# Two residual additions moved into PSUM by identity products

**Trace summary.** The page is one execution under the profiler, slowest core; times in us unless marked ns, Lnnn a source line. Parts: engine busy times, 40 slices in busy tenths (PEclk is TensorE's granted clock), DMA queues, the critical chain, the costliest instruction groups (busy, mean ns, idle before and its releaser), DMA issues.

```text
span 354.5 us, 4198 instructions
## 1 busy us (share of the span) xinstructions
PE 342.9 (97%) x1593; PEld 216.0 (61%) x1598; DVE 179.8 (51%) x538; ACT 67.5 (19%) x157; POOL 38.4 (11%) x63
## 2 busy tenths in 40 slices
PE   7899999999999999989999999999999999999997
PEld 3455756565656666546555655574546598966754
DVE  4946254766647384666763735433752501163431
ACT  2002111010101111002110421022313412073120
POOL 4900000020000000232031000040221100000000
PEclk9999999999999999999999999999999999999999
DMA  7999999998882859999999476675561610000001
GB/s 264 438 385 431 428 427 420 420 370 346 305 324 90 326 210 360 418 379 382 397 426 321 198 265 257 239 285 171 239 258 36 257 55 0 2 0 3 0 0 44
DMA packets 10502, 90.18 MB, mean 254 GB/s; under 512 B 2170, under 2 KB 2823, under 8 KB 6387
## 3 DMA queue, kind: packets, MB, share of 16 engines
q1 hardware_dynamic: 8238, 84.91, 60.7%
q0 software_dynamic: 848, 3.61, 2.9%
q10 hardware_dynamic: 1396, 1.40, 1.2%
HBM read 89.53 MB, written 0.39 MB: 254 GB/s over the span
## 4 chain that ended last, share of the span: by engine, by line
PE 78%; DVE 11%; DMA 6%; issue 1%; SPq 1%; ACT 1%; POOL 1%; DVEq 0%
PE ps L1536 13%; PE ps L1502 11%; PE ps L1481 7%; PE ps L1909 7%; DMA avec<-in_gat_a 6%; PE ps L1728 5%; PE ps L1709 4%; PE ps L1524 2%; PE ps L1821 2%; PE ps L1602 2%; PE ps L2021 2%; PE ps L1980 2%; PE ps L2041 2%; PE ps L1413 1%; DVE ring L881 1%
## 5 line engine op out<-in xcount | busy, mean ns | idle before, releaser
L1502 PE MATMUL ps<-ring,xT 128*128 128x512 f32 (+1 forms) x168 | 56.8, 486 | 1.1 <-DMA ring<-in_gat_w 1.1
L1536 PE MATMUL ps<-ring,h 128*128 128x512 f32 (+1 forms) x168 | 55.6, 486 | 0.0
L1536 PEld LDWEIGHTS ps<-ring,h 128*128 128x128 f32 x168 | 31.2, 190 | 21.9 <-issue 20.1
L1502 PEld LDWEIGHTS ps<-ring,xT 128*128 128x128 f32 x168 | 30.9, 192 | 20.3 <-issue 16.6
L789 DVE CUSTOM_DVE_ANT_0 g<-h,avec 128x768 f32<-128x768 f32 x8 | 7.7, 958 | 36.4 <-ACT h L496 17.9
L496 ACT ACTIVATE h<-ps 128x768 f32<-128x768 f32 (+6 forms) x24 | 13.8, 576 | 60.8 <-PE ps L1502 16.2
L1481 PE MATMUL ps<-ring,xT 128*128 128x512 f32 (+1 forms) x72 | 24.1, 488 | 0.1
L881 DVE TENSOR_SCALAR ring<-ring,idxb,ewb 128x128 bf16<-128x128 bf16 x99 | 22.5, 306 | 0.0
L1481 PEld LDWEIGHTS ps<-ring,xT 128*128 128x128 f32 x72 | 13.4, 190 | 9.3 <-issue 8.4
L1413 PE MATMUL ps<-shiftm 128*128 128x512 bf16 x51 | 15.7, 431 | 3.3 <-POOL shiftm L388 2.1
L382 POOL TENSOR_TENSOR rstd<-var,mhalf 128x1 f32<-128x1 f32 x8 | 4.6, 578 | 122.3 <-DVE var L1366 53.4
(11 more groups left out here) (411 smaller groups left out, 495.8 us busy)
## 6 DMA issues: line engine op xcount, KB each, us to landing
ring<-in_gat_w SPq DMA_DIRECT2D x15, 2304.0 KB, 12.4
avec<-in_gat_a SPq DMA_DIRECT2D x9, 768.0 KB, 10.2
ring<-in_l_w SPq DMA_DIRECT2D x3, 2304.0 KB, 16.0
ring<-in_gat_w SPq DMA_DIRECT2D x6, 384.0 KB, 6.5
ring<-in_l_w SPq DMA_DIRECT2D x2, 1152.0 KB, 12.9
ring<-in_l1f_w1a SPq DMA_DIRECT2D x1, 2304.0 KB, 12.9
ring<-in_l1f_w1b SPq DMA_DIRECT2D x1, 2304.0 KB, 10.9
ring<-in_l1f_w2a SPq DMA_DIRECT2D x1, 2304.0 KB, 13.7
```

The source lines that it names most:

```text
L1502: last = mm(ps[:, at + lo:at + hi], xT[:, c, :], w[:, c, lo:hi], start=(c == 0), stop=(c == C - 1))
L1536: last = mm(ps[:, 4 * WIN + lo:4 * WIN + hi], h2[:, par * D + c * P:par * D + (c + 1) * P], w[:, c, lo:hi], start=(n == 0 and c == 0), sto ...
```

**Old kernel.**

| what | us |
|---|---|
| time, median of three (lowest, highest) | 355.47 (354.43, 356.34) |
| the profiled execution's own time | 356.56 |
| its span in the profile | 354.5 |
| TensorE matmuls busy | 342.9 (97%) |
| VectorE busy | 179.8 (51%) |
| ScalarE busy | 67.5 (19%) |
| GpSimd busy | 38.4 (11%) |
| granted TensorE clock, mean | 1.0 of full |
| the attention product (L1613, four matmuls, 512 and 256 wide, float32) | 1.56 |
| share of TensorE and of VectorE in the chain that ended last | 78%, 11% |

**Task.**

```python
x = x + gat_layer2(elu(gat_layer1(layernorm(x)))) + b      # 8 heads of 768, then one head of 768
# the second layer's attention, for node i: softmax over its edges of leaky_relu(a_s.h[src] + a_d.h[i]), times h
x = x + ffn0(layernorm(x))   # 8 experts of 48, the top two mixed by softmax, gelu; plus a green-function term per node
xn = layernorm(x)            # (x - mean) / sqrt(var + 1e-5), what the next graph layer reads
```

**Change tried.** Where `add_residual` had VectorE add the base in front of the statistics, TensorE now multiplies the base by the identity into the same PSUM region, and the product accumulates on top (`start=False`). VectorE's `measure` takes the statistics straight from PSUM, and ScalarE's `residual_rows` copies each part from PSUM into `x` once it has been measured; the centring and the normalising wait for the copies. In TensorE's program four edge sums move behind the attention product (11 and 8 in place of 15 and 4), 9 fill-in matmuls there become 2, and in the FFN four and two fill-in matmuls give their places to the two identity products.

```diff
--- before.py
+++ after.py
@@ -571,6 +571,13 @@
             head_exp(8)
             head_attnT(8, 0)
 
+            def residual_rows(k, at):
+
+                for n, (lo, hi) in enumerate(HALVES):
+                    act.wait_ge(s("measured"), 2 * k - 1 + n)
+                    copy(x[:, lo:hi], ps[:, at + lo:at + hi]).then_inc(s(("x_part", "residual")[n]), 1)
+
+            residual_rows(1, 0)
 
             part_T(2)
             act.wait_ge(s("top_shifted"), 1)
@@ -581,6 +588,7 @@
             copy(h1[:, H0:2 * H0], ps[:, 4 * WIN:4 * WIN + H0]).then_inc(s("hidT"), 1)
             act.wait_ge(s("l2_ps"), 1)
             copy(wuT, bank(6, C * (DOWN + 1))).then_inc(s("l2_copied"), 1)
+            residual_rows(2, WIN)
             act.wait_ge(s("l2_ps"), 2)
             copy(up_first, bank(0, HID2, 0, DOWN + 1)).then_inc(s("l2_copied"), 1)
 
@@ -731,18 +739,22 @@
                 nc.vector.tensor_scalar(var[:], mv[:, 1:2], LN_EPS, None, ALU.add).then_inc(s("var_ready"), 1)
                 dve.wait_ge(s("rstd_ready"), k)
 
-            def normalise(k, dst, src, signal):
+            def normalise(k, dst, src, signal, copied=None):
 
                 whiten(k)
-                for lo, hi in ((0, D // 2), (D // 2, D)):
+                for n, (lo, hi) in enumerate(((0, D // 2), (D // 2, D))):
+                    if copied is not None:
+                        dve.wait_ge(s(("x_part", "residual")[n]), copied)
                     nc.vector.tensor_scalar(dst[:, lo:hi], src[:, lo:hi], mv[:, 0:1], rstd[:], ALU.subtract, ALU.mult) \
                         .then_inc(s(signal), 1)
 
-            def centre(k):
+            def centre(k, copied=None):
 
                 link(nc.vector.bn_aggr(mv[:], stats[:].rearrange("p a b -> p (a b)")))
                 nc.vector.tensor_scalar(var[:], mv[:, 1:2], LN_EPS, None, ALU.add).then_inc(s("var_ready"), 1)
-                for lo, hi in ((0, D // 2), (D // 2, D)):
+                for n, (lo, hi) in enumerate(((0, D // 2), (D // 2, D))):
+                    if copied is not None:
+                        dve.wait_ge(s(("x_part", "residual")[n]), copied)
                     nc.vector.tensor_scalar(xn[:, lo:hi], x[:, lo:hi], mv[:, 0:1], None, ALU.subtract) \
                         .then_inc(s("xn_ready"), 1)
 
@@ -937,11 +949,17 @@
                         dve.wait_ge(s("residual"), k)
                     statistics(n, x)
 
-            dve.wait_ge(S["xb_ready"], 1)
-            add_residual(1, 0, xb)
-
-
-            centre(2)
+            def measure(k, at):
+
+                for n, (lo, hi) in enumerate(HALVES):
+                    dve.wait_ge(s("rows_ps"), 2 * k - 1 + n)
+                    nc.vector.bn_stats(stats[:, n, :], ps[:, at + lo:at + hi]).then_inc(s("measured"), 1)
+                dve.wait_ge(s("measured"), 2 * k)
+
+            measure(1, 0)
+
+
+            centre(2, copied=1)
             part_T(2)
 
             def grouped(v, groups, n):
@@ -1112,10 +1130,10 @@
             link(nc.vector.tensor_tensor(adj2T[:], adj2T[:], bank(3, P, 2 * P), ALU.add))
             link(nc.vector.tensor_tensor(adj2T[:], adj2T[:], bank(3, P, 3 * P), ALU.add))
             degrees(1, adj2T)
-            add_residual(2, WIN, x)
-
-
-            normalise(3, xn, x, "xn_ready")
+            measure(2, WIN)
+
+
+            normalise(3, xn, x, "xn_ready", copied=2)
             part_T(3)
             half_adjacency(1, adj2T)
             dve.wait_ge(S["xb_ready"], 2)
@@ -1605,15 +1623,18 @@
             sum_edges(range(6, 14))
 
             score_row(8, 0)
-            sum_edges(range(14, 29))
+            pe.wait_ge(S["xb_ready"], 1)
+            for lo, hi in HALVES:
+                mm(ps[:, lo:hi], ident, xb[:, lo:hi], start=True, stop=False)
+            sum_edges(range(14, 25))
             turn_attention(8)
             wait(pe, "attnT_ready", 9)
             wait(pe, "h_rows", 9)
             for lo, hi in HALVES:
-                mm(ps[:, lo:hi], attnT[:, 0, :], h1[:, lo:hi], start=True, stop=True).then_inc(s("rows_ps"), 1)
-
-            sum_edges(range(29, EC)).then_inc(s("edges_summed"), 1)
-            warm_until(9, "var_ready", 2)
+                mm(ps[:, lo:hi], attnT[:, 0, :], h1[:, lo:hi], start=False, stop=True).then_inc(s("rows_ps"), 1)
+
+            sum_edges(range(25, EC)).then_inc(s("edges_summed"), 1)
+            warm_until(2, "var_ready", 2)
             stay_warm(1)
             transpose_rows(xn, "xn_ready", in_halves(2))
             wait_unit(pe, U_L0)
@@ -1646,20 +1667,21 @@
             shift_green(2)
             hidden_first(5).then_inc(s("hid_mm"), 1)
             shift_green(3)
-            stay_warm(4, 1)
+            pe.wait_ge(s("residual"), 1)
+            mm(ps[:, WIN:2 * WIN], ident, x[:, 0:WIN], start=True, stop=False)
             shift_green(4)
             pe.wait_ge(s("hid_scaled"), 1)
             for c in range(3):
                 last = tr(ps[:, 4 * WIN + c * P:4 * WIN + (c + 1) * P], h1[:, c * P:(c + 1) * P], ident)
             last.then_inc(s("hid_ps"), 1)
-            stay_warm(2, 1)
+            mm(ps[:, 2 * WIN:WIN + D], ident, x[:, WIN:D], start=True, stop=False)
             shift_green(5)
             pe.wait_ge(s("hidT"), 1)
             w = unit(U_L0, "l0_w2", "p (c n) -> p c n", c=3)
             for c in range(3):
                 for lo, hi in HALVES:
                     last = mm(ps[:, WIN + lo:WIN + hi], h1[:, H0 + c * P:H0 + (c + 1) * P], w[:, c, lo:hi],
-                              start=(c == 0), stop=False)
+                              start=False, stop=False)
                 if c == 0:
                     shift_green(6)
             last.then_inc(s("l0_weights_used"), 1)
```

**Estimate beforehand.** The prediction took TensorE, with fill-in matmuls in its queue, to bound or nearly bound both places. Gains of 0.85 + 0.2, about 1.05 us of 355.47, gave 354.4 us, range 353.4 to 355.7.

**After the run.** About level: a run takes 0.43% less time than it did.

The changed kernel takes 354.06 us, the median of 18 runs (353.4 to 354.84), beside 355.32 us (354.43 to 356.34) for the kernel before in 18 runs. The ratio is 0.9957 with a 95% interval of 0.9946 to 0.9968, that is 1.1 to 1.9 us less. The profiled execution took 354.58 us, and its span is 352.8 us. A second measurement of the same kernel, further down, gave 354.16 beside 355.41 us, ratio 0.9962 (0.9949 to 0.9976).

The account below looks back on a forecast made before the run.

Parts of the forecast that it names:

- 0.85 + 0.2: Forecast gains: 0.85 us at the end of the attention, about 0.2 us at the end of the FFN.
- VectorE's saving: End of the attention: two additions, 0.69 and 0.41 us, leave VectorE, so rows are centred about 1.1 us earlier.
- The term: Behind the attention product, TensorE's eight sums and three fill-ins end near 160.0, after the rows; 0.85 us gained, not 1.1.
- The identity products: Attention's softmax wait: products of about 1.5 us just fit, using 0.81 us of waiting and about 0.7 from four sums.
- The FFN end: VectorE frees 1.1 us, but up-projection and three fill-ins end near 183.2 on TensorE; only about 0.2 us comes through.
- ScalarE's copies: End of the attention: the copies run beside the second statistics and the aggregation of the statistics; no separate cost given.
- The strongest way to the other side: Edge sums end 0.65 us later, delaying weight loads, and identity products overrun the softmax, outweighing the saving: 356.2 us.
- the three cases: Whole kernel: faster by over 0.5%, chance 0.14; within 0.5%, 0.80; slower by over 0.5%, 0.06.

**Why the prediction was right, and where its sizes were off.**

The main cause of the outcome: with the residual added in PSUM, VectorE no longer adds ahead of its statistics, and TensorE's row transposes at the end of the attention start 3.34 us after the attention product in place of 4.25, the gate's product 4.29 in place of 5.25; at the end of the first FFN the stretch up to the next layer's product fell from 7.12 to 6.87 us. That is 0.96 + 0.25 = 1.21 us in the traces, and 355.32 became 354.06 us (ratio 0.9957, 0.9946 to 0.9968; measured again, 0.9962). Forecast were 0.85 + 0.2 and 354.4 us.

**VectorE's saving.** Two additions, 0.69 and 0.41 us, were counted as 1.1 us. VectorE began to centre 2.54 us behind the product's start in place of 3.78, 1.24 us less. Right in kind, a little small: the two statistics now also run back to back, 1.03 us for both, and the first starts 1.16 us behind the product's start in place of 1.23. The statistics are no slower from PSUM, 0.700 us for 512 columns beside 0.694 from SBUF.

**What bounded the two ends before.** The prediction began with TensorE's fill-ins bounding, or nearly bounding, both places. Nearly was right, bounding was not. In the kernel before the tenth fill-in stands behind a wait for VectorE's variance, and the weight loads for it and for the transposes waited 0.27 and 0.23 us for VectorE; at the FFN the aggregation's weight load waited 0.40 us for VectorE's rows. With the edge sums and fill-ins arranged as in the changed kernel, the wait for the softmax filled, and the additions still on VectorE, the transposes came at 4.26 us as before. It did no harm to the sum, as the prediction compared the end of TensorE's queue before with its end after, and the first of these nearly coincided with the true limit: four edge sums and ten fill-ins back to back would have ended 4.20 us behind the product (an estimate: the sums begin at 1.39 us and take 0.65, a fill-in 0.216), where the transposes began at 4.25.

**What bounds it after.** That TensorE's queue would hold back part of VectorE's gain was right. Seven more fill-ins delayed the transposes by 1.52 us and undid the whole gain (355.9 beside 355.6 us); without the three that are left they start at 3.01 us, so the queue keeps 0.33 us of 1.24. The term was mis-sized in two ways that nearly cancel, and that is luck. It counted nine fill-ins, the recorded ones, going to three, although the program has ten, so that seven go and not six. And it priced one at 0.23 us, 2.11 us over nine, although these 2.11 us hold the whole duration of the last; traces with one, two and three of them show 0.39, 0.59 and 0.81 us, about 0.21 for each further one, and the seven measured 0.217 each. Seven at 0.217 us less 0.65 us of edge sums make 0.87, where the prediction's own rows give 0.80 and it wrote 0.85; 0.91 came to the transposes and 0.96 to the gate.

**The identity products.** They were said to fit just into the wait for the softmax. They did: the attention is turned 3.57 us after the scores' row in both kernels. There was more room than was thought: with all fifteen edge sums left in that wait beside the products, the attention product came only 0.26 us later, and the gate's product no later at all (8.54 us behind the scores' row in place of 8.56, one execution). What the prediction missed is what they do there beside the addition. With the four edge sums moved away and nothing in their place TensorE waited 1.46 us, the granted clock fell to its lower level behind it, the attention product took 2.31 us in place of 1.56 in the trace, ten of twelve executions showed a mean clock of 0.995 or less, and the kernel took 356.67 us, slower than before. With six fill-ins in the wait, in one execution, the clock stayed at full and the product at 1.56 us. So the products take the place that some other work would have had to fill.

**The FFN end.** That only 0.2 us of VectorE's saving would come through, as the up-projection and three fill-ins stand in front of the aggregation, was right in mechanism and near in size: 0.14 us at the start of the aggregation and 0.25 us at the next layer's product. Without those three fill-ins the stretch falls to 6.32 us. Alone, this half could not be seen in the time: two measurements gave ratios of 1.001 (0.9996 to 1.0024) and 1.0005 (0.9988 to 1.0021), both slightly above 1, with the traces 0.25 us shorter. In both, about a quarter of a microsecond more than in the kernel before lies outside the profiled span (2.17 and 2.13 us of time beside the span, before 1.94 and 1.86); what causes it is open. With both halves changed it is not there (1.83 and 1.81 us).

**ScalarE's copies.** They were taken to run beside VectorE's second statistics and the aggregation of the statistics, off the path. They do, with almost nothing to spare: the first copy lands 2.50 us behind the product, and VectorE begins to centre at 2.54. Copying each part twice made VectorE begin 0.48 us later; the queue of TensorE hid 0.33 us of it, and the transposes came 0.15, the gate's product 0.21 us later.

**The strongest way to the other side** was later edge sums delaying weight loads and the products overrunning the softmax. The first of the weight loads behind the edge sums did start 0.65 us later, 2.89 us behind the product in place of 2.24, but nothing waited for it: behind the two stretches nothing moved (169.8 and 169.75 us from the next layer's product to the end). It began 4.58 us behind the product in the kernel with the lowered clock, and that last stretch was 169.79 us there too. The products didn't overrun the softmax.

**The chances.** The time fell by 0.43% (0.32 to 0.54%), within 0.5%, the likeliest of the three cases. The measured 1.26 us between medians is close to the traces' 1.21; the ratio says 1.1 to 1.9.

**What to carry to other kernels.**

When a change shortens one engine's chain, look next at what stands in the queue of the engine that waits for it, fill-in matmuls included: here they kept 0.33 of 1.24 us at one place and 0.55 us at the other, and taking them out as well gave 353.1 and 353.4 us in two measurements (ratios 0.9931 and 0.9936), with a granted clock of 1.0 in all thirteen executions. Then ask which engine is next: ScalarE's first copy landed only 0.04 us before VectorE began to centre. And a fill-in that spans a wait is not idle ballast: before moving real work out of a wait of TensorE, put other work in, and read the granted clock and the duration of the next float32 product afterwards. Compare traces from an event just ahead of the change, since the same product began anywhere from 155.04 to 156.47 us in these traces, a scatter as large as the effect.

**What the runs showed of the hardware.**

A wait of TensorE of 1.46 us, behind 1.95 us of edge sums, was followed by a granted clock of 0.66 over the product and 0.58 over the sums behind it in the profiled execution, half of full from 156.0 to 159.0 us; 4.4 us after the product's start it was full again. Ten of twelve executions of that kernel show a mean clock of 0.995 or less, two show 1.0. With a wait of 0.81 us at the same place the kernel before shows 0.998 or more in all 71 executions whose clock was listed beside the experiments. A float32 product with 768 columns went from 1.56 to 2.31 us by it.

VectorE's statistics over 512 float32 columns took 0.694 us from SBUF and 0.700 us from PSUM. The Trainium skill, in "VectorE: DVE Perf Modes", section "Why PSUM operands drop a tier", caps a float32 operand in PSUM at the basic rate; the trace doesn't contradict it, and as the statistics took the same time from either memory, that cap cost nothing here.
